# One list of 39 expert tiles in three phases in place of two lists of 46, with the down projection in float32

## The diff under test

One list serves all four batches, with 39 tiles; batch 3's ranks continue those of batch 2. The list is read in three phases: 8 tiles once batches 0 and 1 are scattered, 9 more after batch 2, and 22 after batch 3; each phase takes tiles that are full by then, and the last takes all that is left. The down projection is float32 times float32. The high and low halves, and the work that makes them, are gone: DVE writes the scaled second weight where the matmul reads it, and ACT makes one copy of the transposed activations. The wait for that weight moves from before tile 0 to its down product. Batch 2 is scattered before the loop's first store, batch 3 after stores 6 to 9, and the router steps of batch 3 come earlier in the loop. All four batches' results are loaded and summed after the last tile, on DVE.

```diff
-GROUPS = ((0, 1), (2, 3))
+PHASES = (((0, 1), 8), ((2,), 17), ((3,), None))
 ROW = D + 2
 ROW_ID, ROW_W = D, D + 1
 NO_TOKEN = 65535
 
 
-class Group:
-
-
-    def __init__(self, batches, row0, tile0):
-        self.batches, self.row0, self.tile0 = batches, row0, tile0
-        self.tokens = len(batches) * S
-        slots = 2 * self.tokens
-        self.tiles = (slots + E_ * (P - 1)) // P
-        self.rows = E_ * self.tokens + (self.tiles - slots // P + 1) * P
-
-
+CAP = B * S
+
+
+class Phase:
+
+
+    def __init__(self, batches, tile0, until):
+        self.batches, self.tile0, self.tiles = batches, tile0, until - tile0
+
+
+MT = (2 * CAP + E_ * (P - 1)) // P
+SORT_ROWS = E_ * CAP + (MT - 2 * CAP // P) * P
 MG = []
-for _b in GROUPS:
-    MG.append(Group(_b, sum(_g.rows for _g in MG), sum(_g.tiles for _g in MG)))
-MT = sum(_g.tiles for _g in MG)
-SORT_ROWS = sum(_g.rows for _g in MG)
+for _b, _until in PHASES:
+    _known = 2 * S * (_b[-1] + 1)
+    assert _until is None or _until <= -(-(_known - E_ * (P - 1)) // P)
+    MG.append(Phase(_b, MG[-1].tile0 + MG[-1].tiles if MG else 0, _until or MT))
 MGT = max(_g.tiles for _g in MG)
-GROUP_OF = [_n for _n, _g in enumerate(MG) for _ in range(_g.tiles)]
-B_GROUP = {_b: _n for _n, _g in enumerate(MG) for _b in _g.batches}
+PHASE_OF = [_n for _n, _g in enumerate(MG) for _ in range(_g.tiles)]
+CLOSES = {_g.batches[-1]: _n for _n, _g in enumerate(MG)}
...
-        W2T = sb(ctx, "w2T_hi_lo", [P, E_ * EC * 2 * D], F32R)
-        w2tmp = sb(ctx, "w2_scaled", [P, 2, EC, D])
+        W2T = sb(ctx, "w2T", [P, E_ * EC * D])
         HT = sb(ctx, "tile_rows", [P, HT_N, ROW])
         hT_hi = sb(ctx, "tile_hnT_hi", [P, 2, 4 * P], F32R)
         hT_lo = sb(ctx, "tile_hnT_lo", [P, 2, 4 * P], F32R)
         sil = sb(ctx, "silu", [P, 2, FFN])
         up = sb(ctx, "up", [P, 2, EC * P])
-        uT_hi = sb(ctx, "upT_hi", [P, 2, EC * P], F32R)
-        uT_lo = sb(ctx, "upT_lo", [P, 2, EC * P], F32R)
+        uT = sb(ctx, "upT", [P, 2, EC * P])
         Y = sb(ctx, "moe_rows", [P, Y_N, D])
-        YL = sb(ctx, "moe_tokens", [P, 2, 2, NT, D])
+        YL = sb(ctx, "moe_tokens", [P, B, 2, NT, D])
...
-        def w2_part(n, lo):
-            at = n * EC * 2 * D
-            return W2T[:, at:at + EC * 2 * D].rearrange("p (c h d) -> p c h d", h=2, d=D)[:, :, lo, :]
-
-
+        def w2_part(n):
+            return W2T[:, n * EC * D:(n + 1) * EC * D]
...
             def load_results(b):
-                last = MG[B_GROUP[b]].tile0 + MG[B_GROUP[b]].tiles
-                for n in range(Y_N):
-                    sp.wait_ge(sc_s[n], 16 * len(range(n, last, Y_N)))
-                if b >= 2:
-                    sp.wait_ge(fin_s, b - 1)
                 for k in range(2):
-                    sp.dma_start(YL[:, b % 2, k, :, :], tokens[b, :, k, :, :]).then_inc(yl_s[b % 2], 16)
+                    sp.dma_start(YL[:, b, k, :, :], tokens[b, :, k, :, :]).then_inc(yl_s[b], 16)
...
-                g = MG[GROUP_OF[i]]
-                if i == HT_N + 3:
+                g = MG[PHASE_OF[i]]
+                if i == MG[-1].tile0:
                     copy_rows(B - 1)
-                if i == MG[1].tile0 + HT_N + 1:
-                    load_results(0)
-                    load_results(1)
                 if i == g.tile0:
                     for b in g.batches:
                         sp.wait_ge(sent_s[b], 16 * 2 * NT)
-                    sp.wait_ge(tbl_s, GROUP_OF[i] + 1)
+                    sp.wait_ge(tbl_s, PHASE_OF[i] + 1)
...
-            store_out(0)
-            store_out(1)
-            load_results(2)
-            load_results(3)
-            store_out(2)
-            store_out(3)
+            for n in range(Y_N):
+                sp.wait_ge(sc_s[n], 16 * len(range(n, MT, Y_N)))
+            for b in range(B):
+                load_results(b)
+            for b in range(B):
+                store_out(b)
...
             def down(i):
-                pe.wait_ge(ulo_s, i + 1)
+                pe.wait_ge(uT_s, i + 1)
+                if i == 0:
+                    pe.wait_ge(w2s_s, W2_USES)
                 for c in range(EC):
-                    hi, lo = (a[:, i % 2, c * P:(c + 1) * P] for a in (uT_hi, uT_lo))
-                    w = experts[i] * (EC * 2 * D) + c * 2 * D
-                    both = lambda first, last: pe.matmul(up_bank(i)[:, 0:2 * D], hi, W2T[:, bass.ds(w, 2 * D)],
-                                                         start=first, stop=last)
-                    if c < EC - 1:
-                        both(c == 0, False)
-                    pe.matmul(up_bank(i)[:, 0:D], lo, W2T[:, bass.ds(w, D)], start=False, stop=False)
-                    if c == EC - 1:
-                        both(False, True).then_inc(y_mm, 1)
-
-
-            POST = {1: lambda: post_H_last(B - 1), 5: lambda: post_T4(B - 1),
-                    6: lambda: post_logits(B - 1), 11: lambda: post_rank(B - 1)}
+                    w = experts[i] * (EC * D) + c * D
+                    ins = pe.matmul(up_bank(i)[:, 0:D], uT[:, i % 2, c * P:(c + 1) * P], W2T[:, bass.ds(w, D)],
+                                    start=(c == 0), stop=(c == EC - 1))
+                ins.then_inc(y_mm, 1)
+
+
+            POST = {1: lambda: post_H_last(B - 1), 3: lambda: post_T4(B - 1),
+                    4: lambda: post_logits(B - 1), 8: lambda: post_rank(B - 1)}
             tile_T(0)
-            pe.wait_ge(w2lo_s, W2_USES)
             for n in range(MT + 2):
...
             def w2_scale(n):
                 dve.wait_ge(w2t_s, n + 1)
-                if n >= 2:
-                    dve.wait_ge(w2lo_s, n - 1)
-                dve.tensor_tensor(w2tmp[:, n % 2, :, :].rearrange("p c (m a) -> p c a m", a=2),
+                dve.tensor_tensor(w2_part(n).rearrange("p (c m a) -> p c a m", a=2, m=64),
                                   w2_bank(n)[:, :].rearrange("p (c a m) -> p c a m", a=2, m=64),
                                   S3[:, n, :].unsqueeze(2).unsqueeze(3).to_broadcast([P, EC, 2, 64]),
...
+                before = TP[:, 0, 0:E_]
+                own.step(dve.tensor_tensor(TP[:, 1, 0:E_], TP[:, 0, 1:], before, ALU.subtract))
+                own.step(dve.scalar_tensor_tensor(TT[:, 0, E_:], TT[:, 4, E_:], -MAGIC, before, ALU.add, ALU.subtract))
+                own.wait()
+                own.step(dve.tensor_tensor(TP[:, 1, 0:E_], TP[:, 1, 0:E_], TT[:, 0, E_:], ALU.subtract))
...
+                dve.scalar_tensor_tensor(TBL[:, 1, tiles_of], TS[:, 1, cut], TP[:, 4, 0:1],
+                                         TILE_F[:, 1, tiles_of], ALU.add, ALU.add).then_inc(tbl_s, 1)
+                if n + 1 < len(MG):
+                    own.step(dve.tensor_tensor(TP[:, 2, 0:E_], TT[:, 0, E_:], TT[:, 3, E_:], ALU.subtract))
+                    own.wait()
+                    own.step(dve.scalar_tensor_tensor(TP[:, 3, 0:E_], TP[:, 2, 0:E_], float(g.tiles), TT[:, 0, E_:],
+                                                      ALU.add, ALU.min))
+                    own.wait()
+                    own.step(dve.scalar_tensor_tensor(before, TP[:, 3, 0:E_], 0.0, before, ALU.max, ALU.add))
+                    own.wait()
+                    dve.wait_ge(tbl_s, n + 1)
+                    own.step(dve.tensor_scalar(TP[:, 4, 0:1], TP[:, 0, 0:1], float(P), None, ALU.mult))
...
-            def upT_lo(i):
-                dve.wait_ge(uhi_s, i + 1)
-                dve.tensor_tensor(uT_lo[:, i % 2, :], up_bank(i)[:, :], uT_hi[:, i % 2, :].bitcast(F32),
-                                  ALU.subtract).then_inc(ulo_s, 1)
-
             def moe_row(i):
                 dve.wait_ge(y_mm, i + 1)
                 if i >= Y_N:
                     dve.wait_ge(sc_s[i % Y_N], 16 * (i // Y_N))
-                dve.tensor_reduce(Y[:, i % Y_N, :], up_bank(i)[:, 0:2 * D].rearrange("p (a d) -> p d a", a=2),
-                                  AX_X, ALU.add).then_inc(y_s, 1)
+                dve.tensor_copy(Y[:, i % Y_N, :], up_bank(i)[:, 0:D]).then_inc(y_s, 1)
...
-            POST = {1: post_H_last, 6: post_logits, 8: route, 9: pick, 11: slots, 12: lambda b: tile_table(1)}
+            POST = {0: lambda b: tile_table(CLOSES[b - 1]), 1: post_H_last, 4: post_logits, 6: route, 7: pick,
+                    8: slots, 9: lambda b: tile_table(CLOSES[b])}
...
-                if 0 <= n - 1 < MT:
-                    upT_lo(n - 1)
...
-            dve.wait_ge(fin_s, 2)
-            for b in (2, 3):
-                dve.wait_ge(yl_s[b % 2], 32 * (b // 2 + 1))
-                own.step(dve.tensor_tensor(YL[:, b % 2, 0, :, :], YL[:, b % 2, 0, :, :], YL[:, b % 2, 1, :, :],
-                                           ALU.add))
+            for b in range(B):
+                dve.wait_ge(yl_s[b], 32)
+                own.step(dve.tensor_tensor(YL[:, b, 0, :, :], YL[:, b, 0, :, :], YL[:, b, 1, :, :], ALU.add))
                 own.wait()
                 xb = X[:, b * NT:(b + 1) * NT, :]
```

(99 more changed lines are left out.)

## The computation

```python
# x1 = x + tanh(g_xattn) * cross_attention_layer(layernorm(x), ctx); xn = rms(layernorm(x1), g1); h = layernorm(x1) + attention(xn)
hn = rms(h, g2).reshape(T, D)                       # T = 4 * 512 tokens, D = 128
probs = softmax(hn @ w_gate.T)                      # E = 8 experts
tv, ti = top_k(probs, 2)
tv = tv / sum(tv)
rw = zeros((T, E)).at[arange(T)[:, None], ti].set(tv)
for e in range(E):                                  # w1, w3: 448 x 128; w2: 128 x 448, all quantised by groups of 128
    up = silu(hn @ qgroup(w1[e]).T) * (hn @ qgroup(w3[e]).T)
    moe = moe + rw[:, e:e + 1] * (up @ qgroup(w2[e]).T)
return x1 + tanh(g_ffn) * (h + moe)
```

## The kernel as it stood

| what | value |
|---|---|
| time, median of 3 runs (lowest to highest) | 635.86 us (635.44 to 637.86) |
| the profiled execution: its own time, its span | 636.99 us, 635.2 us |
| busy over the span: PE, DVE, ACT, POOL | 500.7, 502.9, 328.7, 367.8 us |
| 470 to 555 us of the span (85 us): PE busy, DVE busy, POOL busy | 69.15, 47.21, 45.05 us |
| 555 to 620 us (65 us): PE busy, DVE busy, POOL busy | 64.86, 47.21, 30.04 us |
| granted clock in 470:490, 490:512, 512:535, 535:555, 555:575, 575:595, 595:620 | 0.83, 0.92, 0.93, 0.83, 0.91, 1.00, 1.00 |
| 620 to 636 us: PE busy, DMA share | 1.33 us, 0.35 |

### Profiler output for the unedited kernel

The page is one execution under the profiler, slowest core; times in us unless marked ns, Lnnn a source line. Parts: engine busy times, 40 slices in busy tenths (PEclk is TensorE's granted clock), DMA queues, the critical chain, the costliest instruction groups (busy, mean ns, idle before and its releaser), DMA issues.

```text
span 635.2 us, 10706 instructions
## 1 busy us (share of the span) xinstructions
PE 500.7 (79%) x3106; PEld 412.1 (65%) x3106; DVE 502.9 (79%) x1367; ACT 328.7 (52%) x773; POOL 367.8 (58%) x604
## 2 busy tenths in 40 slices
PE   2685888941898899888998787988668898499991
PEld 2654856930666578766686555865667777499991
DVE  8989995998889797879988789898534487367772
ACT  1564557134378575665656567565532443245540
POOL 3105759265446974597657887687630767624731
PEclk9976979965799899898998889998878898799996
DMA  8970122000000000000001000010200211214203
GB/s 317 410 293 1 28 90 79 38 1 0 1 2 1 1 1 2 18 1 2 1 11 33 9 2 1 9 35 9 52 18 4 65 46 31 60 43 118 59 25 100
DMA packets 22329, 32.00 MB, mean 50 GB/s; under 512 B 2781, under 2 KB 19169, under 8 KB 21506
## 3 DMA queue, kind: packets, MB, share of 16 engines
q1 hardware_dynamic: 19778, 27.09, 12.4%
q0 software_dynamic: 2496, 4.24, 2.1%
HBM read 15.41 MB, written 15.78 MB: 49 GB/s over the span
## 4 chain that ended last, share of the span: by engine, by line
PE 39%; DVE 29%; POOL 12%; ACT 10%; issue 6%; DMA 2%; SPq 0%; POOLq 0%; DVEq 0%; ACTq 0%
PE bank L758 5%; PE bank L527 4%; PE bank L909 4%; PE bank L693 3%; ACT probsT_hi L1646 3%; ACT probs L1632 3%; DVE neg_max L1197 3%; PE bank L625 2%; DVE bn_parts L944 2%; POOL sorted_rows L1928 2%; POOL probs L1893 2%; PE bank L913 2%; PE bank L889 2%; DVE z_norm_hn_rows L960 1%; PE bank L776 1%
## 5 line engine op out<-in xcount | busy, mean ns | idle before, releaser
L758 PE MATMUL bank<-kT,q_rope 128*128 128x256 f32 (+3 forms) x256 | 101.4, 493 | 12.4 <-ACT probs L1632 11.1
L1893 POOL TENSOR_SCALAR probs<-probs,inv_sum 128x512 f32<-128x512 f32 (+3 forms) x128 | 65.8, 530 | 58.0 <-DVE inv_sum L1205 58.0
L1632 ACT ACTIVATE probs<-bank,neg_max 128x256 f32<-128x256 f32 (+3 forms) x128 | 67.3, 535 | 41.4 <-DVE neg_max L1197 41.3
L1974 POOL DMA_INDIRECT moe_out<-moe_rows,tile_rows x46 | 45.5, 988 | 71.4 <-DVE moe_rows L1453 65.0
L1215 DVE SCALAR_TENSOR_TENSOR probsT_lo<-bank,kv_scale,probsT_hi 128x512 fp32r<-128x512 f32 (+3 forms) x128 | 65.8, 543 | 26.0 <-ACT probsT_hi L1646 25.7
L1646 ACT ACTIVATE probsT_hi<-bank,kv_scale 128x512 fp32r<-128x512 f32 (+3 forms) x128 | 64.6, 536 | 14.8 <-PE bank L776 14.6
L758 PEld LDWEIGHTS bank<-kT,q_rope 128*128 128x128 f32 x256 | 42.6, 205 | 29.7 <-ACT probs L1632 15.8
L1197 DVE TENSOR_REDUCE neg_max<-bank 128x1 f32<-128x256 f32 (+3 forms) x128 | 56.2, 481 | 1.7 <-PE bank L761 1.5
L909 PE MATMUL bank<-w2T_hi_lo,upT_hi 128*128 x184 | 55.2, 352 | 0.4 <-DVE upT_lo L1446 0.2
L776 PE MATMUL bank<-consts,probs 128*128 128x128 f32 x320 | 46.7, 279 | 9.6 <-POOL probs L1893 9.6
L743 PE MATMUL bank<-xnT_hi,wqT_int 128*128 128x256 f32 x128 | 38.2, 319 | 17.0 <-DVE q_sin L1189 16.8
(11 more groups left out here) (279 smaller groups left out, 1504.1 us busy)
## 6 DMA issues: line engine op xcount, KB each, us to landing
sorted_rows<-h_res SPq DMA_DIRECT2D x9, 975.0 KB, 24.7
raw_odd<-in_raw SPq DMA_DIRECT2D x2, 1792.0 KB, 11.0
tile_rows<-sorted_rows SPq DMA_DIRECT2D x46, 65.0 KB, 1.8
moe_tokens<-moe_out SPq DMA_DIRECT2D x8, 256.0 KB, 3.9
raw_even<-in_raw SPq DMA_DIRECT2D x1, 1792.0 KB, 7.3
raw_even<-in_raw SPq DMA_DIRECT2D x1, 1280.0 KB, 10.2
pack<-in_pack SPq DMA_DIRECT2D x1, 1152.0 KB
x_res<-in_x SPq DMA_DIRECT2D x4, 256.0 KB, 3.8
```

Of the source, the lines that this page charges most:

```text
L758: pe.matmul(bank[bk][:, at:at + w], tok(Qr[:, g % 2, :], qt), kT[:, b % 2, h // REP, 0:w], start=True, stop=False)
L1632: ins = act.activation(EB[:, g % 3, E_AT[qt]:E_AT[qt] + w], bank[bk][:, at:at + w], ACT.Exp, bias=nmx[:, g % 4, qt:qt + 1], accum_out=esum ...
L1893: ins = pool.tensor_scalar(e, e, rinv[:, g % 4, qt:qt + 1], 1.0, ALU.mult, ALU.mult)
L1974: pool.indirect_dma_start(moe_rows, bass.IndirectOffsetOnAxis(HT[:, i % HT_N, ROW_ID:ROW_ID + 1].bitcast(U32), 0), Y[:, i % Y_N, :], None, ...
```

## A guess before measuring

PE was taken to set the tile loop's pace. Savings of 18 (tiles), 4 (product), 6 (earlier start) and 2 us (stop), minus 4.5 us (longer end), made 25.5 us less: 610 us, range 602 to 619 us.

## On the chip

Change in run time: -4.0%.

The kernel after takes 611.59 us (median of 4 runs, 608.22 to 613.28), where the kernel before, run beside it, takes 636.86 us (635.44 to 637.94). The ratio is 0.9598, with a 95% interval of 0.955 to 0.9646. The profiled execution has a span of 610.1 us, 25.1 us less than the 635.2 us of before.

A forecast was written before the change was run, and what follows sets the result against it.

The forecast's parts named there:

- Seven tiles fewer, 18 us: In the tile loop, seven tiles fewer at 2.4 to 2.8 us each were to save 18 us.
- The stop before the last phase, 2 us less: Before the last phase, the stop shrinks perhaps 2 us: scattering batch 3 takes POOL about 12 us, behind six tiles.
- The float32 product, 4 us over 39 tiles: In each tile's down product, four float32 matmuls take 0.89 us against about 1.0 us: 0.1 us less a tile.
- hidden behind PE: In the tile loop, the DVE and ACT passes that go were said to be hidden behind PE; no size given.
- the price of the product: For the down product, 0.22 us per 128-column float32 matmul, from the output projection's 7.14 us for 64 records.
- A start of the loop some 6 us earlier: Before the loop, without the weight's low halves on POOL, the loop should start some 6 us earlier.
- The longer end, 4.5 us: After the last tile, results of four batches instead of two are loaded, costing 4 to 5 us more.

## Review

### Why the prediction was right, and where its terms were not

The forecast was 610 us in a range of 602 to 619, and 611.59 us was measured: 25.3 us less, where 25.5 us less was forecast. The total was right, but by luck in good part: two errors of 12 us and more cancelled. The forecast gave the merged list 18 us for its tiles less 4.5 us for the longer end, 13.5 us in all, and the new order of the router work 2 us at the stop. The order alone gave 15.5 us, and the merged list on top of everything else 1.5 us. Only the float32 product with the earlier start, 4 and 6 us, came near its total: in the new order it brings 10.5 us by the ratios (0.9747 to 0.9582) and 12.5 us by the spans of the two traces.

**The main cause of the measured gain is the new order of the last batch's router work together with the float32 down product; the merged list on top of them is nearly neutral.** With the new order alone the kernel took 623.8 us, and with the product alone 623.75 us, each 15.5 us below the 639.27 us of the kernel before on that chip. With both and still two lists it took 610.87 us, 26.8 us below the 637.64 us of before on the other chip. With the list merged as well, it took 609.41 us on the same chip: 1.46 us more of gain, and the intervals of the two (0.9562 to 0.9602 and 0.9525 to 0.958) overlap. In these sums each part is priced beside the others as they stood in that run: the two parts of 15.5 us make 26.8 us and not 31 us together, and the merged list was never run with the old order, where the last phase had its stop already. What it is worth there is not shown.

Between the traces of before and after, with spans 25.1 us apart, the first tile stands 1.5 us later, the first 14 steps are 7.1 us shorter, the way from tile 14 to the last tile is 23.1 us shorter, and the end is 3.7 us longer. Most of the 23.1 us are the seven tiles, some 17 us, and the gap of 6.6 us between tiles 14 and 15 of before, in which DVE made the table of the second list and PE waited for it; a stop of 12.4 and 13.25 us is in both.

**Seven tiles fewer, 18 us: the size is right, but it is not what the merged list brings.** Seven tiles added to the kernel after cost 14 to 17 us. Against two lists in the new order, however, the merged list must begin its last phase at tile 17 and not at 23, since only 17 tiles are sure to be full before batch 3 is in. The scatter of batch 3 then has six tiles less to hide behind, and PE stands still until the rows of tile 17 are in: in the kernel after, PE is busy for 5.43 us of the 13.20 us from tile to tile, 10.8 us more than a tile takes, and with two lists in the new order there is no stop. With the last phase moved to tile 23, by reading tiles that need not be full yet, the kernel took 602.21 us, 7.2 us less.

**The stop before the last phase, 2 us less: wrong.** PE stands still there until the rows of the last phase are in. The stop took 12.4 us before and 13.25 us after, from the start of the tile before it to the start of the one after. The mechanism was read rightly, the scatter of batch 3 on GpSimd and six tiles of PE's work to cover it; the work was sized too low. In the trace of the kernel after, eight scatters and the stores between them hold GpSimd from 507.84 to 521.57 us, each 0.96 us and 0.30 us apart. Then the last must land, SyncE must issue the row loads of the chunk (523.61 to 526.96), and the last of them lands at 528.7 us. The prediction counted 12 us for the scatter, which took 13.7 us, and left out the 7 us of landing, issues and loading behind it. It also saw the new order only at this stop: with two lists, where the last phase begins at tile 23, the same order takes away the whole stop and the gap behind DVE's table as well, and the kernel with it alone took 15.5 us less.

**The float32 product, 4 us over 39 tiles: right in sign, sized by the wrong thing.** PE's own saving is 0.035 us a tile (9.82 us for four tiles with their transposes in place of 9.96 us), 1.4 us in all. The forecast had 0.1 us a tile, because it set 1.0 us, read between two drawn starts, against 0.89 us, a sum of pieces of the chain; in the chain the old product takes 0.92 us. The forecast also said that the passes which go on DVE and ACT are hidden behind PE, and this was the step that failed. They are hidden only from tile 14 on, where the kernels with the new order alone and with order and product take 76.7 and 75.5 us. From tile 0 to tile 14 it is 55.0 us with the halves and 47.3 us without them. One place of it, in the timeline of the kernel with the new order alone:

```profile
482.71 0.60 PE L527 MATMUL bank<-consts,up 128*128 128x128 f32 x4
483.35 0.60 ACT L1732 ACTIVATE upT_hi<-bank 128x512 fp32r<-128x512 f32 x1 [8.34 <-PE bank L527]
483.98 0.69 DVE L1446 TENSOR_TENSOR upT_lo<-bank,upT_hi 128x512 fp32r<-128x512 f32 x1 [8.01 <-ACT upT_hi L1732]
484.58 0.68 DVE L1460 TENSOR_TENSOR h_res<-bank,h_res 128x512 f32<-128x512 f32 x1
...
485.41 0.63 PE L871 MATMUL bank<-consts,tile_rows 128*128 128x128 f32 x4 [2.10 <-DVE h_res L1460]
...
487.45 0.57 PE L895 MATMUL bank<-w3T_int,tile_hnT_hi 128*128 x1
...
487.83 0.57 PE L896 MATMUL bank<-w3T_int,tile_hnT_lo 128*128 x1
```

PE waits 2.10 us for DVE's residual sum, since that stands in DVE's order behind the low half, which waits for ACT's high half, which waits for PE's transposes. In the kernel with the product too, the sum comes first:

```profile
479.64 0.60 PE L522 MATMUL bank<-consts,up 128*128 128x128 f32 x4
479.90 0.69 DVE L1443 TENSOR_TENSOR h_res<-bank,h_res 128x512 f32<-128x512 f32 x1 [6.67 <-PE bank L697]
480.28 0.60 ACT L1707 ACTIVATE upT<-bank 128x512 f32<-128x512 f32 x1 [8.00 <-PE bank L522]
...
480.74 0.63 PE L866 MATMUL bank<-consts,tile_rows 128*128 128x128 f32 x4 [0.49 <-DVE h_res L1443]
...
481.92 0.37 PE L885 MATMUL bank<-w1T_hi,tile_hnT_lo 128*128 x1
...
482.13 0.37 PE L886 MATMUL bank<-w1T_lo,tile_hnT_hi 128*128 x1
```

PE waits 0.49 us. And PE comes out of the longer wait at the lower of its two clock levels: gate and up products start 0.38 us apart (487.45, 487.83, above) where they start some 0.2 us apart at full clock (481.92, 482.13 in the other kernel). The granted clock was 1.00 just before the longer wait (477.8 to 482.7 us) and 0.73 behind it (485.4 to 487.7 us); in the other kernel it was 1.00 on both sides (475.3 to 479.6 and 480.7 to 483.2 us). The windows of the kernel with the new order alone for its first tiles (from tile 0, from tile 2, and from tile 9 on) show a granted clock of 0.84, 0.93 and 0.95:

```profile
472.60:487.70 15.10, 12.75 (x83) 11.91 (x83) 4.60 (x13) 2.38 (x5) 6.42 (x8) 0.84 0.10 32
487.70:502.10 14.40, 14.40 (x101) 13.69 (x101) 7.89 (x15) 8.53 (x14) 5.79 (x9) 0.93 0.09 24
...
512.20:527.60 15.40, 14.28 (x94) 12.82 (x94) 11.31 (x28) 6.88 (x12) 10.70 (x11) 0.95 0.16 47
```

while the kernel with order and product has 0.89, 1.00 and 1.00 in the same tiles. Its window from tile 2 on:

```profile
482.50:495.70 13.20, 13.20 (x101) 12.62 (x101) 5.33 (x12) 8.49 (x13) 6.31 (x9) 1.00 0.12 32
```

In this window PE is busy all the time in both kernels and leaves 101 records in both, and it takes 14.40 us in the one and 13.20 us in the other: 1.2 us of the 7.7 us is the clock, but for the 0.03 us a tile of the product itself. How the rest divides between waits and clock was not separated.

**Where the price of the product came from.** The forecast took 0.22 us for one float32 product of 128 columns from the output projection, two records each, and the trace after confirms it: eight records in 0.89 us. The Trainium skill says under "FP8 and Floating Point Precision", in TensorE Precision Notes, that true float32 takes four passes through the array. By that, if a pass takes one cycle of 2.4 GHz for each column, an estimate for 128 columns is 4 times 0.053 us, or 0.21 us, and the trace agrees with 0.22 us.

**A start of the loop some 6 us earlier: 2.5 to 5.4 us, and hidden in the pair of traces.** The first gate product stands at 469.91 us before and 471.35 us after. But the attention loop before it reached the output of its head 24 at 402.81 us before and at 407.67 us after. In the second trace of the kernel after it was 405.79 us. The only work added ahead of that is a table that takes DVE 0.8 us longer (2.86 us before, 3.65 us after). The rest came in also where the table was the old one: with the new order alone head 24 stands at 404.69 us, and there the 32 records of an output projection just ahead of it took 5.21 us, where the trace before has 3.79 us and that of after 4.17 us; the clock had fallen. From head 24 to tile 0 it is 67.7 to 68.6 us in the three kernels with halves, and 63.2 to 65.2 us in those with the float32 product. Where only the product differs, it is 5.4 us less in the old order, and 3.1 us (two lists) and 2.5 us (one list) less in the new.

**The longer end, 4.5 us: right.** From the silu of the last tile to the end of the span it is 18.5 us before, 22.2 us after, and 22.9 us in the second trace of after, so 3.7 to 4.4 us.

### What to carry to other kernels

A list that is padded once in place of twice saves the time of its tiles only if as many tiles as before can still run ahead of its last part: read the chain at the border of the phases, and count the whole of it, the scatter, its landing, the issue of the loads and their landing, against the tiles that run meanwhile. When a change has several parts, a total that fits is no proof of the terms; here each of two parts alone gave 15.5 us, and the one that stands first in the change's name gave 1.5 us on top of them. A pass on an engine that is idle on average can still delay a short job that stands behind it in that engine's order, and with it the engine that sets the pace.

### What was not expected of the hardware

An indirect scatter holds GpSimd for 0.96 to 1.0 us, and the next one started 0.30 us after its end, so that 12 of them in a row took 15.3 us (506.56 to 521.87 in the kernel after). The last store of the loop landed 2.08 us after its start. The Trainium skill gives in "DMA: Bandwidth & Descriptors", Anatomy of one DMA — SWDGE (gpsimd) path, a fixed cost of about 2.0 us for a DMA issued from GpSimd, and the trace agrees.

The nine profiled executions, whose work up to head 24 is the same but for the 0.8 us of DVE, reached it between 402.81 and 407.67 us. From head 23 to 24 it was 12.0 us before and with the float32 product alone, 13.6 us with the new order alone, and 14.5 and 15.4 us in the two traces of after. Why the clock fell there in some kernels and not in others was not tested. One pair of traces does not show a cause of 3 us in this kernel; stretches after a common mark do.
